# Weights loaded and split inside the first experts' program, in columns of x's buffer

## What was changed

`load_block` is gone. A class `Opening` gives its work to the engines of `early_stages`: SyncE issues x's tile 0 first and the weights between the tiles, and each split stands at one place in the order of an engine. The raw weights lie in columns of x's buffer (`AT`) that x's tiles 4 to 15 fill later, and SyncE waits for the splits before it loads those tiles. GpSimd makes the low parts of `proj` and `ffn`, which VectorE made before.

```diff
-def load_block(nc, k, ins):
...
+class Opening:
...
+    WG, WU, WD, PROJ, FFN = range(5)
...
+    NOW = ("wc", "identb", "sel")
+    LATER = ("biases", "wv_full")
+
+    AT = (12 * TILE, 8 * TILE, 4 * TILE, 12 * TILE, 12 * TILE + PROJECTIONS * P)
+
+    def raw(self, n):
+
+        return self.k.xT[:, self.AT[n]:self.AT[n] + self.parts[n][0].shape[1]]
...
+    def sync(self, sync, t):
+        if t == 0:
+            self.load(sync, self.WG, "wg")
+            self.load(sync, self.WU, "wu")
+            for name in self.NOW:
+                sync.dma_start(self.tensor_of(name), self.ins[name]).then_inc(self.const_loaded, 16)
+        elif t == 1:
+            self.load(sync, self.WD, "wd")
+            for name in self.LATER:
+                sync.dma_start(self.tensor_of(name), self.ins[name]).then_inc(self.later_loaded, 16)
+            sync.wait_ge(self.low_done, self.WG + 1)
+            self.load(sync, self.PROJ, "proj")
+            sync.dma_start(self.raw(self.FFN).bitcast(I32),
+                           self.ins["ffn"]).then_inc(self.loaded[self.FFN], 16)
+        elif t == 3:
+            sync.wait_ge(self.low_done, self.WD + 1)
+        elif t == 11:
+            sync.wait_ge(self.rest_done, 2)
...
+    def begin_scalar(self, act):
+        k, ins = self.k, self.ins
+        act.dma_start(k.ident[:, :], ins["ident"]).then_inc(self.ident_loaded, 16)
+        for c in range(CH):
+            act.dma_start(k.bias[:, c, :],
+                          ins["bias"].partition_broadcast(P)).then_inc(self.const_loaded, 16)
+        act.dma_start(k.bv_row[:, :], ins["bv"].partition_broadcast(P)).then_inc(self.later_loaded,
+                                                                                 16)
...
+    def high(self, act, n):
+        if n == self.FFN:
+            act.wait_ge(self.dequantised, 1)
+        else:
+            act.wait_ge(self.loaded[n], 16)
+        self.nc.scalar.activation(self.parts[n][0][:, :], self.raw(n),
+                                  ACT.Copy).then_inc(self.high_done, 1)
...
+    def low(self, dve, n):
+        dve.wait_ge(self.high_done, n + 1)
+        high, low = self.parts[n]
+        self.nc.vector.tensor_tensor(low[:, :], self.raw(n), high[:, :],
+                                     ALU.subtract).then_inc(self.low_done, 1)
+
+    def rest_low(self, pool, n):
+        pool.wait_ge(self.high_done, n + 1)
+        high, low = self.parts[n]
+        self.nc.gpsimd.tensor_tensor(low[:, :], self.raw(n), high[:, :],
+                                     ALU.subtract).then_inc(self.rest_done, 1)
...
     def sync(self, sync):
-        def load(t, parity):
-            wait_first(sync, self.x_loaded, t * 16)
+        for t in range(TILES):
+            wait(sync, self.x_loaded, t * 16)
             sync.dma_start(column(self.k.xT, t), column(self.source, t)).then_inc(self.x_loaded, 16)
...
+            self.opening.sync(sync, t)
...
+        if self.opening is not None:
+            self.opening.begin_scalar(act)
...
         prepare("copy", 0, 0)
...
+            self.opening.high(act, Opening.WG)
+        prepare("rows", 0, 0)
+        if self.opening is not None:
+            self.opening.high(act, Opening.WU)
+        for s, t in (("high", 0), ("copy", 1), ("exp", 0)):
             prepare(s, t, t)
+        if self.opening is not None:
+            self.opening.high(act, Opening.WD)
+        prepare("rows", 1, 1)
...
+                if self.opening is not None and is_first(t):
+                    if u == 6:
+                        self.opening.high(act, Opening.PROJ)
+                    elif u == 8:
+                        self.opening.high(act, Opening.FFN)
...
+                if self.opening is not None and is_first(t):
+                    if u == 7:
+                        self.opening.rest_low(pool, Opening.PROJ)
+                    elif u == 9:
+                        self.opening.rest_low(pool, Opening.FFN)
...
+            self.opening.low(dve, Opening.WG)
+            self.opening.low(dve, Opening.WU)
+            self.opening.wait_constants(dve)
         for s, t in (("shift", 0), ("moments", 1),
...
+        if self.opening is not None:
+            self.opening.low(dve, Opening.WD)
...
+                if self.opening is not None and is_first(t) and u == 5:
+                    self.opening.dequantise(dve)
...
-        load_block(nc, k, ins)
-        early_stages(nc, k, "early_", ins["xT"])
+        early_stages(nc, k, "early_", ins)
```

More of the change, by code:

```diff
@@ new lines, with __init__, load, tensor_of @@
+class Opening:
+    WG, WU, WD, PROJ, FFN = range(5)
+    def __init__(self, nc, k, m, ins):
+        self.nc, self.k, self.ins = nc, k, ins
+        self.parts = [k.wg, k.wu, k.wd, k.proj, k.ffn]
+        self.loaded = [m.sem(f"loaded{n}") for n in range(5)]
+        (self.ident_loaded, self.const_loaded, self.later_loaded, self.high_done, self.low_done,
+         self.rest_done, self.dequantised, self.constants_set) = m.sems(
+             "ident_loaded const_loaded later_loaded high_done low_done rest_done dequantised "
+             "constants_set")
+    NOW = ("wc", "identb", "sel")
[3 more added lines that the diff above has]
+        return self.k.xT[:, self.AT[n]:self.AT[n] + self.parts[n][0].shape[1]]
+    def load(self, sync, n, name):
+        sync.dma_start(self.raw(n), self.ins[name]).then_inc(self.loaded[n], 16)
+    def sync(self, sync, t):
[16 more added lines that the diff above has]
+            sync.wait_ge(self.rest_done, 2)
+    def tensor_of(self, name):
+        k = self.k
+        return dict(wc=k.wc, identb=k.identb, sel=k.sel, biases=k.biases,
+                    wv_full=k.wv_full)[name][:, :]
+    def begin_scalar(self, act):
[6 more added lines that the diff above has]
+                                                                                 16)
+    def begin_vector(self, dve):
+        k, vector = self.k, self.nc.vector
+        vector.memset(k.minus_half[:, :], -0.5).then_inc(self.constants_set, 1)
+        vector.memset(k.eps[:, :], EPS).then_inc(self.constants_set, 1)
+        vector.memset(k.minus_one[:, :], -1.0).then_inc(self.constants_set, 1)
+    def wait_constants(self, eng):
+        eng.wait_ge(self.const_loaded, 16 * (CH + len(self.NOW)))
+    def wait_later(self, eng):
+        eng.wait_ge(self.later_loaded, 16 * (1 + len(self.LATER)))
+        eng.wait_ge(self.rest_done, 1)
+    def high(self, act, n):
[5 more added lines that the diff above has]
+                                  ACT.Copy).then_inc(self.high_done, 1)
+    def dequantise(self, dve):
+        dve.wait_ge(self.loaded[self.FFN], 16)
+        self.nc.vector.tensor_scalar(self.raw(self.FFN), self.raw(self.FFN).bitcast(I32), DEQUANT, None,
+                                     ALU.mult).then_inc(self.dequantised, 1)
+    def low(self, dve, n):
[8 more added lines that the diff above has]
+                                     ALU.subtract).then_inc(self.rest_done, 1)
@@ L625, with __init__ @@
     OUTPUT = dict(o_high=2, o_low=3, o_project=7, o_add=8)
-    def __init__(self, nc, k, m, sh, source, followed, heads=None):
+    def __init__(self, nc, k, m, sh, source, followed, heads=None, opening=None):
         self.nc, self.k, self.sh, self.source, self.followed = nc, k, sh, source, followed
-        self.heads = heads
+        self.heads, self.opening = heads, opening
         if heads is not None:
@@ L666, in sync @@
     def sync(self, sync):
-        def load(t, parity):
-            wait_first(sync, self.x_loaded, t * 16)
+        for t in range(TILES):
+            wait(sync, self.x_loaded, t * 16)
             sync.dma_start(column(self.k.xT, t), column(self.source, t)).then_inc(self.x_loaded, 16)
-        over_tiles(sync, load)
+            self.opening.sync(sync, t)
     def high(self, act, n, u):
@@ L720, in scalar @@
             prepare("o_high", 1, 1)
-        for s, t in (("rows", 0), ("high", 0), ("copy", 1), ("exp", 0), ("rows", 1)):
+        if self.opening is not None:
[4 more added lines that the diff above has]
+        for s, t in (("high", 0), ("copy", 1), ("exp", 0)):
             prepare(s, t, t)
+        if self.opening is not None:
+            self.opening.high(act, Opening.WD)
+        prepare("rows", 1, 1)
         def tile(t, parity):
@@ L762, in gpsimd @@
         steps = ("low", "diagonals", "deviation")
+        if self.opening is not None:
+            pool.wait_ge(self.opening.constants_set, 3)
+            pool.wait_ge(self.opening.ident_loaded, 16)
         if self.heads is not None:
@@ L792, in vector @@
         router.chain(dve)
+        if self.opening is not None:
+            self.opening.begin_vector(dve)
         nc.vector.memset(router.biased[:, :, EXPERTS:EXPERTS + 2],
@@ L863, in down @@
         n = t * self.UNITS + u
+        if self.opening is not None and is_first(t) and u == 0:
+            pe.wait_ge(self.opening.low_done, Opening.WD + 1)
         if u == 0:
@@ L909, in tensor @@
```

(19 more changed lines are left out.)

## What the kernel has to compute

```python
x = x + 0.5 * _L0_ffn_ref(_layernorm(x), classifier, bias, gate_up_proj, down_proj)   # 32 experts, top 6
x = x + _L0_attn_ref(_layernorm(x), Wq, bq, Wk, bk, Wv, bv, Wo, bo)
x = x + 0.5 * _L0_ffn_ref(_layernorm(x), ...)          # the same weights as above
x = x + 0.5 * _L1_ffn_ref(_layernorm(x), w_gate, w_up, w_down)   # int32 weights times 1/127
x = x + _L1_attn_ref(_layernorm(x), Wq, Wk, Wv)
x = x + 0.5 * _L1_ffn_ref(_layernorm(x), w_gate, w_up, w_down)
```

## Where the time went without the edit

| | |
|---|---|
| time, median of 3 | 3037.14 us (3034.35 to 3043.13) |
| the profiled execution | 3035.41 us, its span 3033.6 us |
| busy over the span | PE 86%, PEld 67%, DVE 83%, ACT 62%, POOL 71% |
| busy in the first 12 us of the span | PE 0, DVE 1.65, ACT 4.75 us |
| last split of `load_block` | DVE, 20.07 us to 21.43 us |
| first issue of a transfer of x | 22.66 us |
| first gate matmul | 36.93 us |

### Profiler output for the unedited kernel

One profiled execution on the slowest core, in us unless ns is written; L12 is line 12 of the kernel. 1 busy time (PEld: TensorE's weight loads), 2 busy tenths in 40 slices (PEclk: granted clock), 3 DMA queues, 4 the chain that ended last, 5 costly groups with the idle time before them and its releaser, 6 DMA issues. The chain is left out here.

```text
span 3033.6 us, 77639 instructions
## 1 busy us (share of the span) xinstructions
PE 2615.8 (86%) x25776; PEld 2018.7 (67%) x25776; DVE 2512.4 (83%) x4163; ACT 1878.2 (62%) x3279; POOL 2168.0 (71%) x1452
## 2 busy tenths in 40 slices
PE   5999999985777777777777777599999999999998
PEld 4777777764555555555555555477777777777776
DVE  5777777777999999999999999477777777777776
ACT  4666666665566656656666656466666666666665
POOL 2666666666899999999999999566666666741156
PEclk9999999998999999999999999799999999999999
DMA  3000000026111111111111111100000000000001
GB/s 117 8 8 7 7 7 7 7 49 134 44 34 35 32 31 33 33 31 31 32 35 31 31 32 29 37 15 12 9 14 14 14 0 1 0 1 0 0 18 39
DMA packets 91207, 77.27 MB, mean 25 GB/s; under 512 B 63456, under 2 KB 72032, under 8 KB 90720
## 3 DMA queue, kind: packets, MB, share of 16 engines
q1 hardware_dynamic: 89552, 75.55, 9.2%
q10 hardware_dynamic: 1552, 0.42, 0.1%
HBM read 50.76 MB, written 25.17 MB: 25 GB/s over the span
## 5 line engine op out<-in xcount | busy, mean ns | idle before, releaser
L1628 POOL TENSOR_TENSOR heads_e<-heads_e,heads_inverse 128x2048 f32<-128x2048 f32 x256 | 1048.6, 4103 | 94.4 <-ACT heads_inverse L1593 90.7
L1601 ACT ACTIVATE heads_e<-heads_score 128x1024 f32<-128x1024 f32 x512 | 511.1, 1024 | 384.0 <-PE heads_score L1498 370.5
L1552 DVE TENSOR_REDUCE heads_top<-heads_score 128x64 fp32r<-128x1024 f32 x512 | 600.2, 1213 | 9.8 <-PE heads_score L1488 9.8
L1559 DVE TENSOR_REDUCE heads_total<-heads_e 128x128 f32<-128x2048 f32 x256 | 582.3, 2275 | 0.0
L776 POOL TENSOR_TENSOR late_h_low<-late_h,late_h_high 128x512 fp32r<-128x512 f32 x256 | 330.2, 1292 | 210.5 <-ACT late_h_high L677 210.5
L776 POOL TENSOR_TENSOR early_h_low<-early_h,early_h_high 128x512 fp32r<-128x512 f32 x256 | 331.0, 1293 | 208.9 <-ACT early_h_high L677 208.7
L1498 PE MATMUL heads_score<-heads_top,heads_minus 128*128 128x512 f32 x1024 | 362.2, 447 | 133.2 <-DVE heads_top L1552 127.3
L1511 PE MATMUL heads_heads<-heads_e,heads_values 128*32 128x128 f32 x8192 | 292.1, 282 | 114.5 <-ACT heads_heads_out L1583 112.4
L1498 PEld LDWEIGHTS heads_score<-heads_top,heads_minus 128*128 128x128 f32 x1024 | 160.0, 190 | 283.8 <-DVE heads_top L1552 265.2
L1488 PEld LDWEIGHTS heads_score<-heads_queries,heads_keys 128*128 128x128 bf16 x8192 | 264.9, 99 | 114.0 <-issue 76.0
L1488 PE MATMUL heads_score<-heads_queries,heads_keys 128*128 128x64 bf16 x8192 | 303.1, 195 | 33.9 <-DMA heads_queries<-thirds_q 19.5
(11 more groups left out here) (277 smaller groups left out, 6041.7 us busy)
## 6 DMA issues: line engine op xcount, KB each, us to landing
heads_keys<-thirds_k SPq DMA_DIRECT2D x512, 32.0 KB
heads_queries<-thirds_q SPq DMA_DIRECT2D x512, 32.0 KB
thirds_q<-early_heads_thirdsq SPq DMA_DIRECT2D x48, 128.0 KB, 2.3
thirds_k<-early_heads_thirdsk SPq DMA_DIRECT2D x48, 128.0 KB, 2.3
xT<-in_xT SPq DMA_DIRECT2D x16, 256.0 KB, 2.7
x_kept<-xT SPq DMA_DIRECT2D x16, 256.0 KB, 2.0
heads_kept<-heads_heads_out SPq DMA_DIRECT2D x256, 16.0 KB
late_heads_in<-heads_kept SPq DMA_DIRECT2D x16, 256.0 KB, 2.8
```

The lines of the kernel that those rows point to most:

```text
L1552: nc.vector.tensor_reduce(top[half][:, :], score[slot][:, :].rearrange("p (b q) -> p q b", b=BATCH), AX.X, ALU.max).then_inc(top_done, 1)
L1559: nc.vector.tensor_reduce(total[slot % 2][:, :], e[slot][:, :, :, :].rearrange("p a q t -> p q a t"), AX.XY, ALU.add).then_inc(summed, 1)
L1601: nc.scalar.activation(e[c][:, :, half * HALF:(half + 1) * HALF, :], score[slot][:, :].rearrange("p (a t q) -> p a q t", a=BATCH // 2, t=2 ...
L1628: nc.gpsimd.tensor_tensor(e[piece][:, :, :, :], e[piece][:, :, :, :], inverse[piece % 2][:, :].unsqueeze(1).unsqueeze(3).broadcast_to([P, ...
```

## Expected

No engine limits the opening, which waits for loads, then tile 0's normalisation; afterwards TensorE sets the pace. From 3037.14 us, 19.2 us saved at the first gate matmul, less 0 to 1 us given back: 3018 us, range 3011 to 3026.

## Measured

Run time went down by 0.59%.

The changed kernel took 3021.57 us (median of 5 runs, 3019.75 to 3022.80) against 3037.14 us: a ratio of 0.9941, 95% interval 0.9930 to 0.9952, or 15.6 us saved. Two further sets of runs of both gave 3022.14 against 3038.90 us and 3022.37 against 3038.81 us. The profiled execution took 3022.80 us, its span 3021.0 us.

The account below looks back on a forecast made before the run.

Parts of the forecast that it names:

- x is copied at about 5.5 us: Opening: ScalarE issues six loads instead of eleven, then its 1.28 us table load, so x is copied at about 5.5 us, before 25.42.
- The rows at 10.6 us: Tile 0's normalisation: 5.1 us from copy to normalised rows, as before, puts the rows at 10.6 us, gate weights' split beside it.
- The first gate matmul at 17.7 us: Opening: up weights' split to 14.0 us, then 3.7 us from the turned rows' copy: gate matmul at 17.7 instead of 36.93 us.
- both things that the forecast held against the change: Opening: small loads land late and added splits stall tile 0, so the opening gains nothing: 3036 us; chance of the same 0.06.
- Given back: 0 to 1 us: Later splits: VectorE's down split fits its idle 4.29 us; GpSimd's about 5 us fits 13 us free: 0 to 1 us lost.
- Whatever starts earlier ends earlier: Once tiles flow, TensorE sets the pace, 39.45 us of 40 busy, so an earlier start carries through to the end.
- the forecast 19.2 us: First gate matmul: at 17.7 us instead of 36.93 us, 19.2 us saved.

## Review

### Why the prediction was right, and where its sum was off

The prediction was 3018 us, between 3011 and 3026 us; 3021.6 us was measured. The direction and its mechanism hold; two terms were mis-sized, the time from the copy of x to tile 0's normalised rows, and the lead that reaches the end.

**The main cause of the gain** is that tile 0's normalisation runs while the weights are loaded and split, instead of behind that. The copy of x, which starts it, moved from 25.42 to 5.36 us and the first gate matmul from 36.93 to 19.32 us, 17.6 us earlier. With one program as in the change and x requested first, but the three splits ahead of x on their engines, the first gate matmul came at 33.07 us, and the kernel took 3038.3 us against 3022.1 us of the change and 3038.9 us of before (a ratio to before of 0.9996, 0.9987 to 1.0006). So the place of the splits is worth 13.75 us at the first gate matmul and 16.2 us of time. How much merging the programs gives by itself is open: in that kernel the down weights' low part was done 6.1 us later than before (23.31 instead of 17.18 us), which gave back most of the 10.1 us that were taken off behind it.

**"x is copied at about 5.5 us" was right**: 5.36 us. ScalarE's issues ended at 4.07 us, and the table load took 1.28 us as before.

**"The rows at 10.6 us" was wrong, and is the step that failed in the sum**: tile 0's normalised rows started at 12.44 us. I took the 5.1 us from the copy to the rows over from the kernel before, where VectorE had no split to make then. Now it subtracts the gate weights' high part at that time, and GpSimd's multiplication of the mean, 0.20 us before, took 1.99 us and ended with that subtraction (12.14 against 12.08 us). With VectorE's split held back until GpSimd was through with this step and the next, the multiplication took 0.20 us and the rows started at 10.36 us: the subtraction stalls it. The Trainium skill, in "SBUF — State Buffer", section "Who interferes with whom", says that a VectorE instruction with two SBUF inputs contends with a GpSimd instruction that reads SBUF, and calls the port pair that they share an exclusive lock; the trace agrees, with 1.99 us beside the subtraction and 0.20 us without it.

**"The first gate matmul at 17.7 us" was 19.32 us.** The late rows account for that: from the copy of the turned rows to the gate matmul were 3.69 us, as forecast. But with the stall gone it came at 18.56 us, 0.76 us earlier and not 1.8, because TensorE then waited for the router's small constants, and began the logits at 16.08 us. I had taken them as landed; the stall had hidden that they weren't. The last of them, `sel` of 24 KB, was issued at 3.13 us, after 2 MB of weights, and landed 12.9 us later. The logits read only `wc`, there at about 11.7 us; they waited because all these transfers are counted on one semaphore. The time of that kernel (3023.25 us against 3022.14 us of the change beside it) can't show 0.8 us. So both things that the forecast held against the change, small loads that land late and splits that stall tile 0, do happen; the stall cost 1.8 us, and the late loads lay behind it.

**"Given back: 0 to 1 us", for the splits of the later weights, fits.** VectorE's split of the down weights lasted 2.28 us, and VectorE still idled 1.65 us for the routing share behind it, where it had idled 4.29 us before. GpSimd's two splits, 2.28 and 2.68 us, fell into a window in which TensorE stayed busy for 20.00 of 20 us. The lead was 19.5 us ahead of these two and 19.3 us at the end of the early stage.

**"Whatever starts earlier ends earlier" was right up to the end of the early stage, and then loose by several microseconds.** The lead was 17.6 us at the first gate matmul and 19.5 us at the first down matmul: in between some of TensorE's matmuls of 512 columns took 0.40 us, where before none took under 0.60 us up to 58 us. It was 19.3 us at the last projection and 18.5 us at the first scores. That the 19.3 us meet the forecast 19.2 us is luck: 1.6 us were lost at the first gate matmul, and 1.9 us that were not forecast came in behind it. About 0.9 us of the lead went at the barrier between the stages, where GpSimd's idle time is 9.20 us before and 10.12 us after (9.10 and 10.03 us in two later traces). The early stage has 13 semaphores more to clear there, the moved program's; that they cost it was not tried by itself.

**From there to the end no loss of lead could be laid to the change.** In the first two traces 6 us were lost, but a second trace of the kernel before took 2283.7 us from the first scores to the end instead of 2275.9 us, while three of the change took 2281.6 to 2281.9 us. One part that varies is the opening of the late stage, 18.6 us in one trace of before and 22.2 us in the other, with granted clocks of 0.82 and 0.83 against 0.50 and 0.50 in the two windows of 10 us. The change got 0.67 and 0.50, 0.50 and 0.50, 0.74 and 0.83 there in three traces, with 21.1, 22.3 and 20.1 us. The Trainium skill says in "TensorE: Matmul & The Clock Gate", Part 1, that how many matmuls run at the low level varies from run to run of the same kernel; it says so of a kernel's start, and these traces show it at the opening of a stage. Between the 18.5 us of lead at the first scores and the 15.6 to 16.8 us of the medians some 2 to 3 us stay open: two traces of before, 7.8 us apart, can't say whether they are chance.

### What to carry to other kernels

Loading and splitting weights in a program ahead of the first tile was on the path as a whole here (20.1 us ahead of the copy of x were saved); the gain lies in running it beside the first tile's chain. Merging the programs with the splits still ahead of the tile brought nothing that can be measured, with the down weights split 6.1 us later than before: the order of the transfers belongs to the plan too. When a duration is carried over from a trace, look at which engines were idle beside it: a 0.2 us step of GpSimd's became 2 us beside a long subtraction of VectorE's. Small constants issued after megabytes of weights arrived late, and became the next wait once the first was gone; what is needed first is better counted on a semaphore of its own (not tried here). A stage's length from one trace of each kernel is no measure of a few microseconds.

### What the runs showed of the hardware that was not expected

- In four cases here a GpSimd operation that started during a VectorE subtraction of two SBUF tiles (128x2048) ended 0.13 to 0.15 us short of that subtraction's end plus its own usual length, as if it did its work when the other was through: 0.20 to 1.99 us for 128x4, 1.26 to 2.33 us for 128x512 (twice), 1.48 to 3.45 us for four of 128x128. Only for the first was the subtraction moved away as a test.
- The opening of one and the same stage took 18.6 us at granted clocks of 0.82 and 0.83, or 22.2 us at 0.50, in two executions of one kernel, and the part of the span behind the first scores 2275.9 or 2283.7 us. One profile of each kernel can put a lead wrong by several microseconds.
- A 24 KB transfer landed 12.3 us after its issue at 3.29 us, after 2 MB of weights on the same queue. The shared queue alone isn't the reason: in the kernel before it was issued from ScalarE's queue at 4.39 us, with the weights on SyncE's, and took 12.3 us as well. A 64 KB transfer on ScalarE's queue took 3.8 us when it was issued at 0.75 us, ahead of the weights, and 11.9 us in the kernel before, issued at 4.99 us.
